# A fused graph layer and mixture of experts: the adjacency load issued one tile further ahead, and POOL's root behind the third gather

**Profile.** How to read it: one execution, slowest core, us unless ns; L and a number is a source line. 1 busy time by engine, 2 the same in 40 slices (tenths; PEclk the granted TensorE clock), 3 DMA queues, 4 the chain that set the end, 5 groups by cost and what they waited for, 6 DMA issues and landing times.

```text
span 2498.9 us, 39058 instructions
## 1 busy us (share of the span) xinstructions
PE 2115.9 (85%) x11841; PEld 1705.2 (68%) x11841; DVE 1795.1 (72%) x3458; ACT 1508.7 (60%) x1989; POOL 1338.1 (54%) x1195
## 2 busy tenths in 40 slices
PE   0289839988489478899969999999999999999997
PEld 0256626665366355666647888888888888888886
DVE  5588868878588768888836666666676666666663
ACT  5667738776478467777725555555555555555553
POOL 0355535554445355555523666665655656566664
PEclk9989969989689788998988999999999999999998
DMA  8858838777377557787534666666666666666663
GB/s 346 358 225 320 323 120 316 306 304 300 113 294 308 200 213 307 293 313 307 207 100 140 154 159 155 161 154 145 161 149 158 153 151 158 142 162 152 160 152 35
DMA packets 211901, 523.22 MB, mean 209 GB/s; under 512 B 53159, under 2 KB 154984, under 8 KB 201437
## 3 DMA queue, kind: packets, MB, share of 16 engines
q1 hardware_dynamic: 134412, 428.08, 45.4%
q0 software_dynamic: 77184, 92.56, 20.0%
q10 hardware_dynamic: 80, 0.02, 0.0%
HBM read 510.74 MB, written 63.06 MB: 230 GB/s over the span
## 4 chain that ended last, share of the span: by engine, by line
PE 53%; DVE 21%; issue 11%; POOL 9%; DMA 3%; ACT 2%; POOLq 1%; DVEq 1%; SPq 0%; ACTq 0%
DVE idx L889 16%; PE bank L1296 15%; PE bank L1298 14%; PE bank L1297 14%; POOL near L519 7%; PE bank L1331 2%; PE bank L1242 2%; PE bank L1224 2%; POOL rstd L533 1%; DVE idx_more L918 1%; DVE sign_sb L911 1%; DMA near<-xn_d,idx 1%; PE bank L1252 1%; DMA sign_sb<-in_x 1%; ACT sign_sb L648 1%
## 5 line engine op out<-in xcount | busy, mean ns | idle before, releaser
L519 POOL DMA_INDIRECT near<-xn_d,idx x512 | 526.7, 1029 | 551.2 <-DVE idx L889 271.4
L889 DVE FIND_INDEX8 idx<-ones,sign_sb 128x8 uint32<-128x8200 bf16 x64 | 556.4, 8693 | 0.0
L648 ACT ACTIVATE sign_sb<-adj_sb,minus_half 128x8192 bf16<-128x8192 int32 x64 | 455.4, 7116 | 98.3 <-DVEq L938 87.5
L593 POOL DMA_INDIRECT gathered<-rows_d,slot_ids x256 | 285.6, 1116 | 392.4 <-DVE slot_ids L1091 284.3
L613 POOL DMA_INDIRECT out<-y_sb,add_ids x256 | 432.4, 1689 | 107.4 <-issue 86.1
L729 ACT ACTIVATE silu<-bank 128x512 f32<-128x512 f32 x256 | 151.8, 593 | 453.6 <-PE bank L1298 453.6
L1296 PE MATMUL bank<-slots_high,w_high 128*128 128x512 f32 x1024 | 407.6, 398 | 11.7 <-issue 8.5
L1298 PE MATMUL bank<-slots_high,w_low 128*128 128x512 f32 x1024 | 401.2, 392 | 0.0
L1297 PE MATMUL bank<-slots_low,w_high 128*128 128x512 f32 x1024 | 401.0, 392 | 0.0
L1110 DVE TENSOR_TENSOR eh_sb<-silu,bank 128x512 f32<-128x512 f32 x256 | 175.4, 685 | 269.7 <-ACT silu L729 269.7
L1242 PE MATMUL bank<-mean_diag,near 128*128 128x128 f32 x2048 | 255.8, 285 | 131.4 <-POOLq L563 108.1
(11 more groups left out here) (141 smaller groups left out, 3513.1 us busy)
## 6 DMA issues: line engine op xcount, KB each, us to landing
adj_sb<-in_adj SPq DMA_DIRECT2D x64, 4096.0 KB
w_sb<-in_w SPq DMA_DIRECT2D x192, 512.0 KB, 4.1
rows_d<-row SPq DMA_DIRECT2D x64, 160.0 KB, 1.9
sign_sb<-in_x SPq DMA_DIRECT2D x8, 1024.0 KB, 8.0
xn_d<-adj_sb SPq DMA_DIRECT2D x8, 1024.0 KB, 7.9
x_sb<-in_x SPq DMA_DIRECT2D x64, 128.0 KB
xn_sb<-xn_d SPq DMA_DIRECT2D x64, 128.0 KB
near<-xn_d,idx POOLq DMA_INDIRECT x512, 2.5
```

Of the source, the lines that this page charges most:

```text
L519: pool.indirect_dma_start(out=out_ap, out_offset=None, in_=xn_d, in_offset=bass.IndirectOffsetOnAxis(idx_ap, 0), bounds_check=T - 1, oob_i ...
L593: pool.indirect_dma_start(out=gathered[s][:, q, :], out_offset=None, in_=rows_d, in_offset=bass.IndirectOffsetOnAxis(slot_ids[t.slot(4)][: ...
L648: act.activation(sign_sb[:, i.slot(2), 0:T], adj_sb[:, i.slot(2), :], ACT.Sign, bias=minus_half[:, :], scale=1.0, accum_out=sign_sum[:, i. ...
L889: dve.max_index(idx[s][:, :], ones8[:, :], sign_sb[:, s, :]).then_inc(idx_ready, 1)
```

**Timings so far.**

- time, median of 3 (lowest to highest): 2508.97 us (2503.15 to 2514.04)
- the profiled execution: time, span: 2500.61 us, 2498.9 us
- DVE in 400 to 500 us, in 700 to 800 us: busy 88.58, 87.55 us of 100
- ACT in the same: 79.83, 78.23 us
- DMA in 0 to 100 us: 376 GB/s, share 0.94
- DMA in 400 to 500 us: 313 GB/s, share 0.81
- granted TensorE clock in 400 to 500 us: 0.93 of full speed
- start of L889 in three steps on end: 704.15, 720.35, 736.55 us
- sign_sb waiting for the adjacency, 180 to 1400 us: 6.8 us in 9 waits, longest 2.3 us
- sign_sb waiting for sign_free (the further rounds): 87.5 us in 7 waits, longest 25.4 us
- chain that ended last, whole span: PE 53%, DVE 21%, issue 11%, POOL 9%, DMA 3%, ACT 2%

**Reference program.**

```python
def _layernorm(x):  # mean 0, variance 1 along the last axis, eps 1e-5
    ...
def _L0_gnn_ref(X, A, W_nb, b_nb, W_line, b_line, neibor_num):   # neibor_num = 64
    Ab = A > 0
    keep = Ab & (jnp.cumsum(Ab.astype(jnp.int32), axis=1) <= neibor_num)
    cnt = keep.sum(axis=1, keepdims=True).astype(X.dtype)
    nb_mean = (keep.astype(X.dtype) @ X) / jnp.maximum(cnt, 1.0)
    xj = jax.nn.leaky_relu(nb_mean @ W_nb.T + b_nb)
    xi = jax.nn.leaky_relu(X @ W_line.T + b_line)
    return xi + jnp.where(cnt > 0, xj, 0)
def _moe_forward(x):          # 64 experts, top 8, capacity 512 slots each
    probs = softmax(x @ gate_w.T + adaptive_bias)
    topw, topi = top_k(probs, 8); topw = topw / (sum(topw) + 1e-8)
    # every expert e: silu(x @ w1[e]) * (x @ w3[e]) @ w2[e] for the tokens that
    # chose it, up to 512, added back with their weights
    shared = silu(x @ ws1) * (x @ ws3) @ ws2
    return out + shared
x = x + _L0_gnn_ref(_layernorm(x), adj, ...)     # x (8192, 256) f32, adj (8192, 8192) int32
x = x + _moe_forward(_layernorm(x))
```

**Patch.** SP issues the adjacency load of tile 2 ahead of the loop, and in step i the load of tile i+3 in place of i+2. Each load still waits until the sign of the tile that held its buffer is done, which for tile i+3 is tile i+1. The small loads and the stores of a step come behind it as they did. On POOL `second_root` stands behind the third gather and not the fourth.

```diff
             x_load(Tile(0, 0))
+            adj_load(Tile(0, 2))
 
             def step(i, valid):
-                if valid(-2):
-                    adj_load(i.back(-2))
+                if valid(-3):
+                    adj_load(i.back(-3))
                 if valid(-1):
                     x_load(i.back(-1))
...
                     for k in range(NBR):
                         gather(near[:, i.slot(2), k, :], idx[i.slot(2)][:, k:k + 1], near_in[i.slot(2)][k])
-                        if k == 3 and valid(2):
+                        if k == 2 and valid(2):
                             second_root(i.back(2))
```

**Outcome.** The kernel now needs 0.56% less time.

| | before | after |
|---|---|---|
| time, median | 2508.64 us (13 runs) | 2493.96 us (13 runs, 2486.31 to 2505.88) |
| ratio, 95% interval | | 0.9944 (0.9929 to 0.9959) |
| span of the profiled execution | 2498.9 us | 2492.3 us |
| granted clock of TensorE | 0.935 | 0.952 |

The kernel is faster by 0.56%, some 15 us, where 48 were forecast; the time lies inside the range only at its slow end (2502). The first thing that the profile shows is on the DMA side. These are its rows of DMA issues after: queue, count, KB each, median us from issue to landing.

What follows compares the result with a forecast made beforehand. The prediction took DVE and POOL's chain to bound plain steps at 16.2 us, with two other loops limiting the gain to steps of 15.2 to 15.5. 54 steps times 0.9 is 48 us, giving 2461 us, between 2427 and 2502.

Steps and rivals of the forecast that it cites:

- What bounds the loop: Tile loop, plain steps: DVE and POOL's chain of find, gathers, root and shift sets 16.2 us, and would close at 14.9.
- The rounds for crowded rows and the expert stage stay as they are: Further gather rounds of crowded tiles, and the expert stage: no change in time was forecast.
- the sum: Whole kernel: 54 plain steps of 64, each 0.9 us shorter, make 48 us and give 2461 us.
- The second loop: SP's loads: sign, 12.5 us loading, xn to projection copy 8.7, row to sign 9.9; two steps, 15.5 us each.
- The clock: TensorE's shared expert, sums and projection with ACT's copy: 14.7 us at full clock, up to 16.4 where it is low.
- The way to the other side: Tile loop: xn arrives 14.5 us after the sign, sharing queues with an unpausing load; 16.6 us a step, about 2530 us.

**Why the prediction fell short.**

The main cause of the small gain is that gathers in flight together with the 4 MB adjacency load land late. In the 51 plain steps (those of the last 59 without a further round or a turn of the program's loop) the change moved the load's landing from 18.1 to 24.9 us after the start of the find (medians), and the landing of the tile's last gather from 22.3 to 25.8, while TensorE wants the gathered rows from 23.8 on. With only half of each row of the adjacency loaded, and all else as in the change, the load landed at 18.4 us, the last gather at 22.1, and a plain step took 14.9 us (median) in place of 15.7. With the root's edit alone the kernel took 2492.1 us (0.9946), with the load's edit alone 2520.3 us (1.0046), with both 2494.0 us (0.9944). The root's edit brought all of the gain. The early load cost 11 us by itself and added nothing to the root's. The root's edit alone fell short of the forecast too, as there the eighth gather ran into the next load in eleven steps and took 5.4 to 9.5 us.

**What bounds the loop: right.** The prediction said that DVE and POOL pass the end to each other (find, four gathers, root, shift), and that one gather less makes 14.9 us of 16.2. Near 744 us in the changed kernel DVE no longer idles ahead of the shift, and with only half of the adjacency loaded the find came every 14.9 us. But in the changed kernel that chain no longer set the step; the load and the gathers did.

**"The rounds for crowded rows and the expert stage stay as they are": wrong for the rounds, and put at nothing in the sum.** A tile with rows of more than eight neighbours finds and gathers once more, and the next step waits for the landing. The last gather of such a round, in one of the three tiles, landed after 7.27 us in place of 2.73. The three tiles took 176.6 us in place of 161.2; with the load's edit alone they took 174.4, with the root's alone 160.1. So these 15 us are the early load's. The four long steps where the program's loop turns took 94.5 us in place of 86.0. They grew with either edit alone (92.5 with the load's, 91.4 with the root's), and why is not shown. That is 24 us lost which the sum didn't hold, and the plain steps fell short of it by 22. The sum had counted the DMA only where the plain step waited for it.

**The second loop: the wrong transfer in it, and a size too small.** The prediction made a loop over two steps, from the end of a sign over the 4 MB load, the arrival of xn behind it and TensorE's products to the next sign but one, of 15.5 us a step. But an xn load serves TensorE one step later than the prediction had it. The one issued at 726.17 us is read near 754.0, not at 737.1, so it has 28 us to land. With these small loads moved ahead of the adjacency the time stayed at 2495.7 us. Where xn was put stand the gathers, which landed with the load: a load issued at 725.12 us, the sums resumed at 738.23, ACT's row at 746.26, a sign from 748.85 to 755.96, and behind it the next load but one at 756.24. That is 31.1 us for two steps, 15.6 for one. The load took 13.4 us and not the 12.5 estimated. The 51 plain steps had a mean of 15.72 us where 15.2 to 15.5 were forecast; the gain was 0.51 us a step and not 0.9, 26 us and not 48.

**The clock: not what held the steps.** The prediction set TensorE's loop at 14.7 us at full clock and up to 16.4 where it is low. The changed kernel has a stretch at full clock. These are the same 100 us after and, below, before: window and its length, busy us and instructions of PE, PEld, DVE, ACT and POOL, granted clock, DMA share, GB/s.

```profile
200.00:300.00 100.00, 88.14 (x464) 63.70 (x463) 89.59 (x183) 79.44 (x83) 58.96 (x67) 1.00 0.86 326
```

```profile
200.00:300.00 100.00, 89.93 (x451) 63.24 (x450) 87.97 (x169) 82.19 (x79) 54.08 (x60) 0.94 0.81 312
```

The granted clock is 1.00 there after the change, the 2.4 GHz level throughout, and the steps in it still took 15.4 to 16.3 us. With half of the adjacency loaded it was 0.98 in the same 100 us, and six of the seven steps that start there took 14.8 to 15.2.

**The way to the other side was named with the right cause, and at a wrong place.** It said that the small loads and the gathers would now share the queues with a load that never pauses, but priced it by the arrival of xn. The sharing wasn't new, either: in the kernel before, the first gather of a tile took 8.2 us beside the load and the eighth 2.5. The change laid the load over the fourth to the eighth gather, and this the prediction priced at nothing.

**What to carry to other kernels.**

A prefetch that is never waited for can still cost time: moving its issue lays it over other transfers, and small ones on another queue then land with it. Before moving a large load, ask which small transfers will be in flight in its new place, how many of them there are in the rare long steps too, and what waits for the last of them. Before comparing two medians of landing times, ask whether they are of the same transfers: here the profile's 2.5 and 9.2 us were of the eighth gather and of the second and third. Here the root's edit alone reached the same time without the load's edit; and when one edit shortens a step, look at what the other stages were timed against (here, the eighth gather just ahead of the next load).

**What the runs showed of the hardware.**

Without a load beside it, a gather of 128 rows on POOL's queue took 2.1 to 2.7 us (medians of the eighth gathers with half of the adjacency loaded, and of the further rounds before). Issued while a 4 MB load was in flight on SP's queue, it landed late. In the kernel before, the first gather of a tile went out 4.6 us behind the load (median) and took 8.2 us, and the eighth, behind the load's end, took 2.5. After the change the fourth went out 3.1 us behind the load and took 10.2 us; those that the chain of waits shows landed, but for two, 12.8 to 14.6 us after the load's issue, about when the load (13.4 us) did. Issued right beside the load, 0.2 us ahead of it, a gather took 8.79 us.

The trace's counts of DMA packets show how the two share the engines. An eighth gather with no packet of the adjacency beside it (in the kernel before, 725.0 to 726.2 us) is 48 packets of queue 0, POOL's, or 3 for each of the 16 DMA engines. These are queue, packets, MB and share of the 16 engines:

```profile
q0 software_dynamic: 48, 0.00, 2.6%
```

With the load and several gathers in flight (in the changed kernel, 728 to 736 us):

```profile
q1 hardware_dynamic: 107, 3.51, 102.1%
q0 software_dynamic: 103, 0.09, 3.7%
```

The packets of queue 1, SP's, are of 32 KB there and take 1.22 us each (102.1% of 8 us on 16 engines, divided by 107), and for each of them one packet of the gathers goes out. Over 38 loads of the changed kernel, counted while a gather issued over 5 us ago was waiting, there were 1926 packets of the gathers to 1928 of the load. So a waiting gather needs some 3 x 1.22 = 3.7 us (an estimate from these rows) of shared time where its own packets need next to none, and the gathers behind it queue up until the load's 8 packets for each engine are through. The rows themselves come late, and not only the signal of their landing: the gathers' packets in those 8 us, with 0.09 MB in all, go out one at a time between the load's. One thing is left open: a gather issued into a running load starts late besides. In the kernel before, a load went out at 709.14 us and a gather at 713.73, but from 714 to 718 us the trace has 48 packets of queue 1 and none of queue 0. No run here tells why.

The Trainium skill's page "DMA: Bandwidth & Descriptors", section "Queues, rings and completion order", says that each DMA engine goes round between the queues that have work, packet by packet. The trace agrees, with the 103 packets beside 107. Taking turns by packets is not sharing evenly by bytes: the gathers had 0.09 MB of the 3.6 in that window. The same section says that the write that raises a semaphore lands only after every earlier write of that DMA engine, across its queues. No run here separates what this adds. It didn't hold a gather back to the load's end: the gathers issued 0.9 us ahead of the load of 725.12 us and 0.7 behind it landed at 730.2 and 735.1, and the load at 738.4.
